# Sums of squares of the queries: channel halves added on VectorE, two batches in one TensorE product with a two-column operand

## The diff under test

VectorE adds, for each tile, partitions 64 to 127 of the squares onto partitions 0 to 63, and writes the result to the lower or the upper 64 partitions of a buffer, according to the half of the batches. The stationary operand of a TensorE product then holds 64 half sums of one batch below and 64 of another above, and the two-column operand `mean_2` keeps them apart: 16 products for each eight tiles in place of 32. They are issued behind three tiles of each eight (6, 5 and 5 products). ScalarE writes the squares in an order of buffers that lets the addition write into one that is free. VectorE waits for its addition to be complete before it goes on.

```diff
+            for half in range(2):
+                for c in range(2):
+                    dve.memset(mean_2[64 * half:64 * half + 64, c:c + 1], 1.0 / D if c == half else 0.0).then_inc(s_prep, 1)
...
-                    if r == 0:
-                        act.wait_ge(s_ss, KTILES + 4 * i + m - 1)
-                    act.activation(sqr[m % 2][:, :, r, :], by_batch(bank(n % 4)), ACT.Square, scale=1 / WSCALE).then_inc(s_sq, 1)
+                    if m % 2 == 0 and r == 0 and not (isinstance(i, int) and i == 0 and m == 0):
+                        act.wait_ge(s_kr2, KTILES + QTILES * i + n)
+                    elif m % 2 == 1 and r == 0:
+                        act.wait_ge(s_ss, KTILES + 2 * i + m // 2)
+                    act.activation(sqr[(m // 2 + m) % 2][:, :, r, :], by_batch(bank(n % 4)), ACT.Square, scale=1 / WSCALE).then_inc(s_sq, 1)
...
+            def add_halves(i, n):
+
+                m, r = n // 4 % 4, n % 4
+                to = 64 * (m % 2)
+                src = sqr[(m // 2 + m) % 2]
+                dve.tensor_tensor(sqr[m // 2 % 2][to:to + 64, :, r, :], src[0:64, :, r, :], src[64:P, :, r, :],
+                                  ALU.add).then_inc(s_kr2, 1)
+                dve.wait_ge(s_kr2, KTILES + QTILES * i + n + 1)
+
...
                     rotate(bank(n % 4), n % 4, n // 4 % 2, 0)
+                    add_halves(i, n)
                     if not (first and n < 2):
                         query_low(i, n - 2)
...
-            def query_squares(i, m, part):
-
-                h = m % 2
+            def query_squares(i, c, part):
+
                 if part == 0:
-                    pe.wait_ge(s_sq, KTILES + QTILES * i + 4 * m + 4)
-                for b in range(4 * part, 4 * part + 4):
-                    c = 2 * i + (HK * (16 * h + b) + m // 2)
-                    mm = pe.matmul(bank(7)[:, c:c + 1] if isinstance(i, int) else bank(7)[:, ds(c, 1)],
-                                   lhsT=sqr[h][:, b].rearrange("p r s -> p (r s)"), rhs=mean_d[:, :], start=True, stop=True)
-                if part == 3:
+                    pe.wait_ge(s_kr2, KTILES + QTILES * i + 8 * c + 8)
+                for b in range([0, 6, 11][part], [6, 11, 16][part]):
+                    at = HK * b + 2 * i + c
+                    both = bank(7)[:, 0:B * HK].rearrange("p (h n) -> p n h", h=2)
+                    mm = pe.matmul((both[:, at:at + 1, :] if isinstance(at, int) else both[:, ds(at, 1), :]).rearrange("p a h -> p (a h)"),
+                                   lhsT=sqr[c][:, b].rearrange("p r s -> p (r s)"), rhs=mean_2[:, :], start=True, stop=True)
+                if part == 2:
                     mm.then_inc(s_ss, 1)
...
-                    if m > 0:
-                        query_squares(i, m - 1, n % 4)
-                    elif not isinstance(i, int) or i > 0:
-                        query_squares(i - 1, 3, n % 4)
+                    if n % 8 in (1, 2, 3):
+                        if m >= 2:
+                            query_squares(i, 0, n % 8 - 1)
+                        elif not isinstance(i, int) or i > 0:
+                            query_squares(i - 1, 1, n % 8 - 1)
```

More of the change, by code:

```diff
@@ L126, in encoder_attention_memory @@
         mean_d = sb(ctx, "mean_d", [P, 1])
+        mean_2 = sb(ctx, "mean_2", [P, 2])
         eps_qk = sb(ctx, "eps_qk", [P, 1])
@@ L476, in load_values @@
                 elif isinstance(b, int) and b == 1:
-                    sp.wait_ge(s_ss, KTILES + 16)
+                    sp.wait_ge(s_ss, KTILES + HK)
                 else:
@@ L913, in _ @@
                 query_high(QTURNS - 1, n)
-            act.wait_ge(s_ss, KTILES + 16)
+            act.wait_ge(s_ss, KTILES + HK)
             act.activation(nrq[:, :], bank(7)[:, 0:B * HK], ACT.Sqrt, bias=eps_qk[:, :]).then_inc(s_rms, 1)
@@ L1067, in _ @@
                 dve.tensor_scalar(tn, tn, PI, -PI, ALU.min, ALU.max).then_inc(s_ang, 1)
+            for half in range(2):
+                for c in range(2):
+                    dve.memset(mean_2[64 * half:64 * half + 64, c:c + 1], 1.0 / D if c == half else 0.0).then_inc(s_prep, 1)
+            done[0] += 4
             dve.wait_ge(s_al, 2)
@@ L1669, in _ @@
             pe_queries(QTURNS - 1)
-            for part in range(4):
-                query_squares(QTURNS - 1, 3, part)
+            for part in range(3):
+                query_squares(QTURNS - 1, 1, part)
             def scores(n, b, k):
```

## What the kernel has to compute

```python
D, HQ, HK = (128, 32, 8)

def _rmsnorm(t, w):
    var = jnp.mean(t * t, axis=-1, keepdims=True)
    return t * jax.lax.rsqrt(var + EPS) * w

q = jnp.einsum('bsd,ed->bse', x, Wq).reshape(bsz, seqlen, HQ, D)
q = _rmsnorm(q, q_norm_w)
q = _rope(q, pos)
scores = jnp.einsum('bqhd,bkhd->bhqk', q, k_all) * SCALE
```

## Where the time went without the edit

| | before |
|---|---|
| time, median of 3 | 1411.83 us (1410.8 to 1413.27) |
| profiled execution | 1410.88 us, span 1409.1 us |
| granted TensorE clock, mean | 0.937 |
| PE busy | 1236.2 us (88%) |
| DVE busy | 1017.2 us (72%) |
| ACT busy | 725.6 us (51%) |
| POOL busy | 743.7 us (53%) |

### Its profile

How to read it: one execution, slowest core, us unless ns; L and a number is a source line. 1 busy time by engine, 2 the same in 40 slices (tenths; PEclk the granted TensorE clock), 3 DMA queues, 4 the chain that set the end, 5 groups by cost and what they waited for, 6 DMA issues and landing times.

```text
span 1409.1 us, 33034 instructions
## 1 busy us (share of the span) xinstructions
PE 1236.2 (88%) x9582; PEld 804.3 (57%) x9582; DVE 1017.2 (72%) x1872; ACT 725.6 (51%) x1348; POOL 743.7 (53%) x1118
## 2 busy tenths in 40 slices
PE   0873747688799999998999999999999998999995
PEld 0541514244345656665888888888888886444442
DVE  7638789589837899988788888888888885433235
ACT  2225251233244455534777877877877876323123
POOL 4715040154325689967777777777777772000020
PEclk9966777799899999998999999999999999999997
DMA  7100000042395576635778877777777778955001
GB/s 191 51 0 0 1 0 0 30 135 88 126 310 174 154 203 185 179 101 146 201 213 213 210 205 210 209 213 211 211 205 210 208 213 228 294 158 143 1 1 60
DMA packets 152634, 207.52 MB, mean 147 GB/s; under 512 B 16257, under 2 KB 106625, under 8 KB 152322
## 3 DMA queue, kind: packets, MB, share of 16 engines
q1 hardware_dynamic: 133458, 180.86, 45.7%
q10 hardware_dynamic: 19120, 25.96, 5.9%
HBM read 154.33 MB, written 52.43 MB: 147 GB/s over the span
## 4 chain that ended last, share of the span: by engine, by line
PE 72%; DVE 14%; issue 6%; ACT 2%; POOL 2%; ACTq 1%; SPq 1%; POOLq 1%; DMA 0%; DVEq 0%
PE psum L1581 14%; PE psum L1718 12%; PE psum L1768 12%; PE psum L1689 12%; PE psum L1703 8%; PE psum L1646 2%; PE psum L1721 2%; PE psum L1467 2%; DVE cacc L1138 2%; PE psum L1701 1%; PE psum L1571 1%; PE psum L1486 1%; PE psum L1691 1%; DVE ab L1240 1%; DVE ab L1241 1%
## 5 line engine op out<-in xcount | busy, mean ns | idle before, releaser
L1329 DVE CUSTOM_DVE_ANT_0 prob<-psum,mask,nrow 128x544 f32<-128x544 f32 x256 | 199.5, 780 | 89.3 <-PE psum L1691 85.8
L653 POOL TENSOR_SCALAR prob<-prob,ri 128x544 f32<-128x544 f32 x256 | 184.3, 720 | 106.4 <-DVE ri L1336 97.2
L1581 PE MATMUL psum<-x,w 128*128 128x512 f16 x960 | 227.9, 389 | 1.4 <-DVE vo L1280 1.4
L1689 PE MATMUL psum<-kring,q 128*128 128x512 f16 x768 | 223.3, 381 | 3.0 <-POOL kring L618 1.7
L929 ACT ACTIVATE phi<-psum 128x512 f16<-128x512 f32 (+1 forms) x256 | 166.6, 651 | 101.9 <-PE psum L1703 101.9
L1718 PE MATMUL psum<-phi,vring 128*128 128x128 f16 x2048 | 206.7, 219 | 2.6 <-DVE plo L1342 1.7
L1342 DVE TENSOR_TENSOR plo<-psum,phi 128x512 f16<-128x512 f32 (+1 forms) x256 | 193.8, 757 | 13.2 <-ACT phi L929 4.7
L921 ACT ACTIVATE prob<-prob,mx 128x544 f32<-128x544 f32 x256 | 192.4, 752 | 7.7 <-DVE mx L1329 1.1
L618 POOL COPY kring<-KT 128x256 f32 x512 | 188.6, 399 | 11.2 <-issue 3.8
L1718 PE MATMUL psum<-plo,vring 128*128 128x128 f16 x1024 | 184.7, 219 | 0.0
L1718 PEld LDWEIGHTS psum<-phi,vring 128*128 128x128 f16 x2048 | 168.1, 98 | 2.9 <-ACT phi L929 1.9
(11 more groups left out here) (266 smaller groups left out, 2212.2 us busy)
## 6 DMA issues: line engine op xcount, KB each, us to landing
vring<-vc_s SPq DMA_DIRECT2D x512, 128.0 KB, 3.0
q_s<-stage SPq DMA_DIRECT2D x16, 1024.0 KB, 5.7
o_s<-oring SPq DMA_DIRECT2D x32, 512.0 KB, 2.6
q<-q_s SPq DMA_DIRECT2D x31, 512.0 KB, 3.2
oland<-o_s SPq DMA_DIRECT2D x8, 1792.0 KB, 12.3
KT<-in_vc ACTq DMA_DIRECT2D x32, 256.0 KB, 2.9
vc_s<-KT ACTq DMA_DIRECT2D x32, 256.0 KB, 3.2
wland<-in_wqT SPq DMA_DIRECT2D x8, 1024.0 KB, 8.9
```

What stands on the lines that cost most here:

```text
L653: pool.tensor_scalar(prob[:, slot, :], prob[:, slot, :], ri[:, slot:slot + 1], PSCALE, ALU.mult, ALU.mult).then_inc(s_pn, 1)
L1329: dve.tensor_tensor_reduce(out=prob[:, slot, :], in0=score(k), in1=mask[:, k // 8 % 2, :], scale=nrow[:, k // 8 % 2, group(k):group(k) + 1 ...
L1581: mm = pe.matmul(out, lhsT=lhsT, rhs=rhs, start=(k == 0 and a + b == 0), stop=(k == KC - 1 and a == 1))
L1689: pe.matmul(s[:, 0:LC].rearrange("p (a c) -> p a c", c=S), lhsT=q, rhs=kring16[:, par, 0:NPP, l, S * g:S * g + S], start=m == 0, stop=m == 2)
```

## Expected

VectorE was taken to bound the query stage: 50 us added less 17 us of its waiting lengthens it by 33 us, TensorE's saving becoming idle time. Forecast 1443 us, range 1427 to 1460 us.

## On the chip

The edit cost 5.8% of the run time.

The changed kernel takes 1495.02 us (median of 4 runs, 1493.72 to 1500.68) against 1411.32 us for the kernel before (median of 4): a ratio of 1.058, 95% interval 1.0561 to 1.0607. It is slower by 83.7 us. The profiled execution of it took 1500.68 us, span 1498.7 us, and the profiled one of before 1410.88 us, span 1409.1 us.

The account below looks back on a forecast made before the run.

Parts of the forecast that it names:

- VectorE, not TensorE, would set the pace of the query stage: Query stage, 64 tiles: VectorE takes over the pace at some 3.8 to 3.9 us a tile on average, splits included.
- The new addition: VectorE, query stage: adding two fp32 halves takes about 0.73 us, like the low fp16 part; 64 of them are 46.6 us.
- its wait: VectorE, query stage: waiting for its own addition costs some 0.06 us each, an estimate, 4 us in all.
- VectorE's 23.4 us of waiting: VectorE's waiting for squares in the query stage, the room for the added 50 us; 17 was subtracted, some 6 unusable.
- Nothing behind the stage was to change: After the query stage: the prediction claimed that nothing there changes.
- a backlogged tile: VectorE, query stage: such a tile takes it 2.72 us before the change, plus 2.96 us for a split every eighth tile.
- a stage 33 us longer: Query stage, from about 212 us: grows by 50 - 17 = 33 us.
- TensorE's saving: TensorE, query stage: halved squares free about 0.39 us a tile, 25 us over 64, but this becomes idle time.
- such a dip: TensorE's clock may dip in the new pauses of the query stage; the four banks should hide most; no size given.

## Afterwards

### Why the prediction was wrong

**What was right.** The prediction said that VectorE, not TensorE, would set the pace of the query stage. VectorE is busy for 97% of the stage now (89% before), and a tile takes 4.40 us where TensorE needs 2.61 us for its projection. The new addition was put at 0.73 us and its wait at 0.06 us; together they measured 0.72 us (0.69 us busy and 0.03 us idle, 46.1 us over 64 tiles, where 50 had been allowed). Of VectorE's 23.4 us of waiting it was expected to use 17; 17.8 went, though not to the addition alone. Nothing behind the stage was to change, and it did not: 755.7 us against 756.0. The stage was put at about 212 us and is 220.7 us, which the forecast of its growth does not use.

**What failed: the low part was taken as unchanged.** The prediction put a backlogged tile at 2.72 us and added only the new instruction to it, so it forecast about 3.5 us a tile and a stage 33 us longer; a tile takes 4.40 us and the stage is 86.1 us longer. The step that the sum lacked is what the new instruction does to its neighbour. VectorE's operation that makes the low fp16 part of the rotated query (the query minus its high fp16 part, "the low part") went from 0.73 to 1.61 us, 64 times: 56.5 us, more than the addition itself. This is the main cause of the outcome. VectorE's new addition, which reads its two operands from SBUF, now takes the moment just ahead of GpSimd's rotary addition. GpSimd's addition waits for it (1.77 us, and 1.27 us with the new addition cut to 0.18 us), and the low part, which also reads two operands from SBUF, follows 0.67 us after the recorded start of GpSimd's addition and stands until that ends.

That was shown in three ways. With the low part put ahead of the addition, the addition took 1.61 us and the low part 0.70 us: the second of the two pays. With GpSimd's addition cut to 16 of 512 tokens and VectorE's program untouched, the low part fell back to 0.77 us and the time to 1445.95 us, 32.8 us above the kernel before, which is where the prediction had put the whole change (33 us, 1443 us). With the new addition cut to one token in 32, 11.8 us of work in all, the low part still took 1.62 us and the kernel was still 55 us slower than before. Merely putting the same addition between the second and third rotary product brought 1470.72 us, 24 us less than the changed kernel: the low part was back at 0.71 us, and the addition took 0.69 us in 28 tiles, where GpSimd was done, and about 1.47 us in the 36 where GpSimd was splitting a piece of a cache.

The Trainium skill has this rule in "SBUF — State Buffer", section "Who interferes with whom": a VectorE instruction with two SBUF inputs contends with a GpSimd instruction that reads SBUF, the port pair that they share is an exclusive lock, and the order of issue decides which one blocks. The traces agree: the low part ends 0.55 us after GpSimd's addition does, which is most of the 0.69 us that it takes alone, so it got little or nothing done while that ran. The same section says that a GpSimd instruction which only writes does not contend, and the trace of the kernel before agrees: while a GpSimd fill of 1.81 us ran from 601.07 us, a low part that started at 602.11 us took 0.69 us. With the new addition moved between the rotary products, one such addition that started at 651.66 us took 0.69 us beside the same fill, which ran for 1.80 us from 651.41 us.

**It could be read before.** The kernel before already showed the turn-taking. GpSimd's rotary addition took 1.77 us with a low part started 0.04 us ahead of it. At the first tile of the stage, which has no low part, it took 1.27 us, and GpSimd's split of a page of the key cache, the same number of elements, took 1.15 us when VectorE left it alone; the 0.5 to 0.6 us between them are the wait for the low part. Beside a split of weights, which also reads two SBUF operands, GpSimd's addition took 3.30 us. From the timeline of the kernel before, first tile, the fill and the low part beside it, and the split of weights:

```profile
434.52 1.27 POOL L623 TENSOR_TENSOR ab<-ab 128x512 f32<-128x512 f32 x1 [7.27 <-DVE ab L1241]
...
601.07 1.81 POOL L635 MEMSET vnew<- 128x2048 f16 x1
...
602.11 0.69 DVE L1289 TENSOR_TENSOR stage<-ab,stage 128x512 f16<-128x512 f32 x1
...
602.72 2.28 DVE L1110 SCALAR_TENSOR_TENSOR w<-wland,w 128x2048 f16<-128x2048 f32 x1
...
602.83 3.30 POOL L623 TENSOR_TENSOR ab<-ab 128x512 f32<-128x512 f32 x1
```

The split ended at 605.00 us and GpSimd's addition 1.13 us later. Before the change the order was kind: in each tile the low part was VectorE's only such operation behind the rotary products, it went first, GpSimd paid, and GpSimd was not the bottleneck. The change gives VectorE two of them in a row. The first still goes ahead of GpSimd's addition, the second falls behind it, and so the engine at the limit pays too.

**The account.** From the first rotary product to the reciprocal that ends the stage: the addition with its wait +46.1 us, the low part +56.5, idle time ahead of the rotary products 23.4 to 5.6, that is -17.8, splits of weights 21.4 to 20.7, that is -0.7, and a wait of 4.0 us for the last products, which before cost VectorE nothing. That is 88.1 us; measured are 86.1 us (220.7 to 306.8), and since records of neighbouring operations overlap by up to 0.08 us, the sum is not exact. Without the low part it is 31.6 us, beside the 33 us predicted; 4.0 of these are the wait at the end, for which the prediction had no term, so that the nearness is in part luck.

**TensorE's saving.** It was called idle time, and that holds only in part. With each product of the squares issued twice, as many as before the change, the kernel took 1510.15 us, 15 us more than with them once, and not the same. Of that the stage shows 12.0 us, for 41.1 us of added work on TensorE. 6.9 us stand behind the last tile, where the products wait for the last addition and run at the lower of TensorE's clock levels; 4.6 us are waits within the stage. So the saving exists, 12 to 15 us, where the prediction allowed nothing and put it at 25 us if TensorE set the pace.

**The clock.** The granted clock of the stage fell from 0.99 to 0.87, once TensorE had pauses in every tile. The prediction expected such a dip, mostly hidden, and it is: VectorE's waits for squares are 2.0 us behind the first tile, and the wait for the last products is 4.0 us. The price of the clock in the stage is at most these 6.0 us.

### What to carry to other kernels

Before giving an instruction to an engine with room, look at what runs beside its new place on the engines that share a path to memory with it: in this kernel VectorE's operations with two SBUF operands and GpSimd's additions and subtractions in SBUF took turns whole, and the one that started second carried the other's remaining time inside its own duration. Check in the timeline which of the pair starts first; here another place for the same addition brought back 24 of the 84 us. A mean duration that differs between two places with the same shape (0.73 and 1.61 us for the low part here) is the sign of such turn-taking, and the list of waits has no line for it.

### What the runs showed of the hardware that was not expected

- The turns alternate. In a tile of the changed kernel VectorE's new addition goes first, then GpSimd's addition, recorded as begun 0.05 us behind it, then the low part, although GpSimd's following operation is recorded as begun by then; that one takes 1.60 us in place of 1.15.
- In the changed kernel the new addition follows the third rotary product after 0.72 us (601.02 to 601.74 us) and the low part follows the new addition after 0.72 us (601.74 to 602.46 us), although VectorE waits for a completion only in the second case. In the kernel before a rotary product followed a low part after 0.61 us (607.04 to 607.65 us), and all of these show 0.68 or 0.69 us of duration. So the wait for its own completion adds nothing that these start times show; what makes the 0.11 us was not tried.
- The 16 two-column products behind the last tile took 6.99 us, more than 20 one-column products at the end of the stage before (40 records, 4.86 us): 0.218 us a record against 0.122. TensorE had been idle for the 13.4 us ahead of them, and the granted clock was 0.50, the lower of its two levels (1.2 of 2.4 GHz), while they ran. The stretch of the changed kernel (PE, PEld, DVE, ACT, POOL busy, then the granted clock):

```profile
725.00:735.00 10.00, 0.00 (x0) 0.00 (x0) 9.77 (x13) 1.26 (x2) 6.47 (x8) 0.56 0.37 106
735.00:742.50 7.50, 7.05 (x33) 6.96 (x34) 3.76 (x6) 0.66 (x2) 6.11 (x10) 0.50 0.39 108
```
